# Rounding of FP4 weights with a constant from a floor and a square, added by accumulating transfers

## What was changed

The floor of the rounding constant is filled in by GpSimd as bfloat16; ScalarE makes a scaled square of the quotient instead of its absolute value; one accumulating transfer adds the square to the floor, and a second adds that sum to the quotient. VectorE then subtracts once, where it added and subtracted. The bound (the divisor) moves from GpSimd to VectorE. The wide slots of the forward stage are gone. In the distances, three groups of operations stand in another order, and TensorE waits for the copied sums later.

```diff
@@ distances, VectorE
                 for t in range(NT):
                     z_low(0, t)
-                c_low(1)
                 evac_bb(0)
                 stats(1)
+                c_low(1)
+                c_low(2)
                 scale(1)
                 for t in range(NT):
                     normalise(1, t)
                 squares(1)
-                c_low(2)
-                root(0)
                 for t in range(NT):
                     z_low(1, t)
                 evac_bb(1)
+                root(0)
+                root(1)
                 correct(0)
-                root(1)
                 c_low(3)
@@ distances, ScalarE
                 for t in range(NT):
                     z_high(1, t)
-                    if t == 0:
-                        root_square(0)
                 squared(1)
+                root_square(0)
+                inverse_root(1)
                 c_square(2)
-                inverse_root(1)
                 c_high(3)
@@ distances, TensorE, multiply
                     pe.wait_ge(zlo_ready, b * NT + NT)
-                    pe.wait_ge(bb_ready, b + 1)
                     pe.wait_ge(clo_ready, q + 1)
...
+                    pe.wait_ge(bb_ready, b + 1)
                     nc.tensor.matmul(pd[q % 2][:, :], c["ones"][0:2, :],
...
@@ slots
-WIDE = (0, 4, 8, 12, 15)
+WIDE = ()
-MAX, MUL, ADD, SUB, SCALE, INVERT = range(6)
+MAX, MUL, SUB, SCALE, BOUND, INVERT = range(6)
-    order = [(0, MAX), (1, MAX), (0, MUL)]
+    order = [(0, MAX), (1, MAX), (0, MUL), (1, MUL), (2, MAX)]
     for w in range(n):
-        order += [(w, ADD), (w + 1, MUL), (w, SUB), (w + 2, MAX), (w, SCALE)]
+        order += [(w + 2, MUL), (w + 3, MAX), (w, SUB), (w, SCALE)]
...
-                more = {ADD: 12, INVERT: 4}.get(one[1], 0)
+                more = {SUB: 60}.get(one[1], 0)
...
+FLOOR, CURVE = 1.078125 * 2.0 ** 22, 0.435 * 2.0 ** 11
+SUMS = 3
@@ Weights.vector
-        elif step == ADD:
+        elif step == SUB:
             if first:
-                dve.wait_ge(self.raised[n], g * 2 + 2)
-            nc.vector.scalar_tensor_tensor(a[:, at], p[:, at], MAGIC, a[:, at], ALU.max, ALU.add)
-        elif step == SUB:
-            nc.vector.scalar_tensor_tensor(a[:, at], p[:, at], MAGIC, a[:, at], ALU.max, ALU.subtract)
+                dve.wait_ge(self.added, 16 * (w + 1))
+            at = slice(i * PART, (i + parts) * PART)
+            nc.vector.tensor_tensor(a[:, at], self.coarse[w % SUMS][:, at], a[:, at], ALU.subtract)
@@ Weights.gpsimd
+        for w, (_, _, _, k) in enumerate(UNITS):
+            n, g, _, _ = self.of(w)
+            width, coarse = k * P, self.coarse[w % SUMS]
+            if w >= SUMS:
+                m, _, before, blocks = self.of(w - SUMS)
+                pool.wait_ge(self.scaled_ready[m], before + blocks)
+            nc.gpsimd.memset(coarse[:, 0:width], FLOOR)
+            pool.wait_ge(self.raised[n], 2 * g + 2)
+            small, nb = self.of_blocks[w % 4], width // FP4
             nc.gpsimd.tensor_scalar(small["scale"][:, 0:nb], small["max"][:, 0:nb], -WS / 6.0, -WS * 1e-12,
-                                    ALU.mult, ALU.min).then_inc(self.bounded[n], 1)
+                                    ALU.mult, ALU.min).then_inc(self.floored, 1)
+            pool.wait_ge(self.floored, w + 1)
+            pool.dma_start(coarse[:, 0:width], self.square[n][:, 0:width], accum_op=ALU.add).then_inc(self.stepped, 16)
+            pool.wait_ge(self.stepped, 16 * w + 16)
+            if w:
+                pool.wait_ge(self.added, 16 * w)
+            pool.dma_start(self.a[w % SUMS][:, 0:width], coarse[:, 0:width], accum_op=ALU.add).then_inc(self.added, 16)
@@ Weights.scalar
                 act.wait_ge(self.normal[n], g + 1)
-                nc.scalar.activation(self.q[n]["p"][:, at], self.q[n]["a"][:, at], ACT.Abs,
-                                     scale=RAISE).then_inc(self.raised[n], 1)
+                if g:
+                    act.wait_ge(self.stepped, 16 * (w - 1))
+                nc.scalar.activation(self.square[n][:, at], self.a[w % SUMS][:, at], ACT.Square,
+                                     scale=CURVE).then_inc(self.raised[n], 1)
```

More of the change, by code:

```diff
@@ L684, in _ @@
         path_room.clear(pool, gr)
-        for chunk in range(2 * CHUNKS_):
-            fill.gpsimd(pool, chunk)
+        fill.gpsimd(pool)
     @block.tensor
@@ L1213, in needs @@
         if step == INVERT:
+            made_by = [(w, BOUND, 0)]
+        if step == BOUND:
             made_by = [(w, MAX, k - 1)]
@@ L1216, in needs @@
             made_by = [(w, INVERT, 1)]
-        if step == ADD and i == 0 and w == 0:
-            made_by = [(0, MUL, k - 1)]
         if step == SUB:
-            made_by = [(w, ADD, i)]
+            made_by = [(w, MUL, k - 1)]
         if step == SCALE:
@@ L1245, in places @@
                     whole[w] = chunk >= CHUNKS_
-                    small += [(w, INVERT, half) for half in range(whole[w], 2)]
+                    small += [(w, BOUND, 0)] + [(w, INVERT, half) for half in range(whole[w], 2)]
     return held, {one: now // 4 for one, now in made.items()}, not parts and not small
@@ L1276, in __init__ @@
         self.raw = [sb(f"raw{n}", [P, D]) for n in range(2)]
-        (self.loaded, self.measured, self.bounded, self.normal, self.raised, self.scaled_ready, self.turned, self.hi,
-         self.low, self.kept) = (sem(n) for n in (
-             "loaded", "measured", "bounded", "normal", "raised", "scaled", "turned", "hi", "low", "kept"))
+        (self.loaded, self.normal, self.raised, self.scaled_ready, self.turned, self.hi, self.low, self.kept) = (
+            sem(n) for n in ("loaded", "normal", "raised", "scaled", "turned", "hi", "low", "kept"))
+        self.floored, self.stepped, self.added = (
+            es.enter_context(nc.semaphore(f"p_{name}")) for name in ("floored", "stepped", "added"))
     def room(self, es, wgu, wd):
@@ L1288, in room @@
                           for n in range(4)]
-        self.q = [dict(a=sb(f"a{n}", [P, D]), p=sb(f"p{n}", [P, D], BF16)) for n in range(2)]
+        self.a = [sb(f"a{n}", [P, D]) for n in range(SUMS)]
+        self.square = [sb(f"square{n}", [P, D], BF16) for n in range(2)]
+        self.coarse = [sb(f"coarse{n}", [P, D], BF16) for n in range(SUMS)]
         self.scaled = [sb(f"scaled{n}", [P, D]) for n in range(2)]
@@ L1319, in sync @@
             n, g, before, k = self.of(w)
-            due = -4 * (w == 0) if w < 2 else PAIR_OF[w - 2, MUL, 2 * UNITS[w - 2][3] - 1] // (CH // 2) + 1
+            due = -4 * (w == 0) if w < 2 else PAIR_OF[w - 2, MUL, 2 * UNITS[w - 2][3] - 1] // (CH // 2)
             if due != chunk:
@@ L1340, in vector @@
         nc, (n, g, before, k) = self.nc, self.of(w)
-        small, a, p, raw = self.of_blocks[w % 4], self.q[n]["a"], self.q[n]["p"], self.raw[n]
-        at, piece, nb = slice(i * PART, (i + parts) * PART), PART // FP4, k * P // FP4
+        small, a, raw = self.of_blocks[w % 4], self.a[w % SUMS], self.raw[n]
+        piece, nb = PART // FP4, k * P // FP4
         first, ends = i == 0, i + parts == 2 * k
@@ L1346, in vector @@
                 dve.wait_ge(self.loaded[n], g * 16 + 16)
[L1347 to L1350, removed]
+            nc.vector.tensor_reduce(small["max"][:, i * piece:(i + parts) * piece],
+                                    self.blocks(raw, i, parts), AX.X, ALU.max, apply_absolute_value=True)
+        elif step == BOUND:
+            nc.vector.tensor_scalar(small["div"][:, 0:nb], small["max"][:, 0:nb], (1 + 2.0 ** -23) / 6.0, 1e-12,
+                                    ALU.mult, ALU.max)
         elif step == INVERT:
             some = slice(0, nb) if whole[w] else slice(0, 4 * piece) if first else slice(4 * piece, nb)
-            dve.wait_ge(self.bounded[n], 2 * g + 2)
             nc.vector.reciprocal(small["inv"][:, some], small["div"][:, some])
@@ L1373, in vector, with gpsimd @@
                 scaled.then_inc(self.scaled_ready[n], 1)
[L1375 to L1386, removed]
-            nc.gpsimd.tensor_scalar(small["scale"][:, 0:nb], small["max"][:, 0:nb], -WS / 6.0, -WS * 1e-12,
-                                    ALU.mult, ALU.min).then_inc(self.bounded[n], 1)
+    def gpsimd(self, pool):
+        nc = self.nc
+        for w, (_, _, _, k) in enumerate(UNITS):
[7 more added lines that the diff above has]
+            small, nb = self.of_blocks[w % 4], width // FP4
+            nc.gpsimd.tensor_scalar(small["scale"][:, 0:nb], small["max"][:, 0:nb], -WS / 6.0, -WS * 1e-12,
+                                    ALU.mult, ALU.min).then_inc(self.floored, 1)
[5 more added lines that the diff above has]
+            pool.dma_start(self.a[w % SUMS][:, 0:width], coarse[:, 0:width], accum_op=ALU.add).then_inc(self.added, 16)
     def scalar(self, act, chunk, pair):
```

## The computation

```python
def _align_one(small, large):               # for each of 16 batches, 512 rows of 512
    D = sqrt(max(aa + bb - 2 * small @ large.T, 0))
    R = _dtw_cost(D)                        # r[i,j] = D[i,j] + min(up, left, diag)
    i_idx, j_idx, valid = _backtrack(R, T_small, T_large)
    return zeros.at[j_idx].add(small[i_idx] * valid)
x = x + align(ctx_1024, layernorm(x))
def fp4_quant_dequant(x):                   # blocks of 16
    scale = max(max(abs(xb)) / 6, 1e-12)
    idx = searchsorted([0.25, 0.75, 1.25, 1.75, 2.5, 3.5, 5.0], abs(xb / scale))
    return [0, 0.5, 1, 1.5, 2, 3, 4, 6][idx] * sign(xb) * scale
# gate, up: 1408 x 512, down: 512 x 1408
x = x + fp4_linear(silu(fp4_linear(z, w_gate)) * fp4_linear(z, w_up), w_down)   # z = layernorm(x)
```

## The kernel as it stood

| what | before |
|---|---|
| median of 3 runs | 605.92 us (605.85 to 606.48) |
| profiled execution, its span on the slowest core | 605.98 us, 604.2 us |
| VectorE busy | 529.7 us (88%) |
| TensorE busy | 464.5 us (77%) |
| ScalarE busy | 277.5 us (46%) |
| GpSimd busy | 117.0 us (19%) |
| weight pieces on VectorE, 63.5 to 260.5 us | 187 of 128 columns, 352 of 64 columns, 38 inversions |
| weight pieces on VectorE, 266 to 396 us | 297 of 128 columns, 15 inversions |
| last weight piece on VectorE begins | 386.3 us |
| granted TensorE clock, mean | 0.706 |

### Its profile

How to read it: one execution, slowest core, us unless ns; L and a number is a source line. 1 busy time by engine, 2 the same in 40 slices (tenths; PEclk the granted TensorE clock), 3 DMA queues, 4 the chain that set the end, 5 groups by cost and what they waited for, 6 DMA issues and landing times. The chain is left out here.

```text
span 604.2 us, 9643 instructions; the slowest of 8 cores (600.7 to 604.2 us)
## 1 busy us (share of the span) xinstructions
PE 464.5 (77%) x2311; PEld 260.7 (43%) x2311; DVE 529.7 (88%) x2634; ACT 277.5 (46%) x853; POOL 117.0 (19%) x199
## 2 busy tenths in 40 slices
PE   2686378777878777745656656677998999999997
PEld 2333255555555555522323333333443444444443
DVE  5848699999999999979999999968779879868793
ACT  2557246565555666646665656611142132222212
POOL 6512100010000000001100110022527414221121
PEclk9979555555555555555555555568999999999999
DMA  8513223222223222141111110020112414222231
GB/s 234 169 66 81 63 53 52 35 51 35 52 34 53 36 51 35 28 122 36 31 36 31 32 36 15 1 88 19 35 38 54 92 38 81 66 58 43 65 49 52
DMA packets 92790, 33.95 MB, mean 56 GB/s; under 512 B 81232, under 2 KB 81744, under 8 KB 92736
## 3 DMA queue, kind: packets, MB, share of 16 engines
q1 hardware_dynamic: 92736, 33.35, 24.8%
HBM read 20.19 MB, written 6.26 MB: 44 GB/s over the span
## 5 line engine op out<-in xcount | busy, mean ns | idle before, releaser
L709 PE MATMUL edge<-f_R,shift_back 128*128 128x2 f32 x376 | 110.3, 363 | 55.1 <-DVE f_R L666 50.5
L709 PEld LDWEIGHTS edge<-f_R,shift_back 128*128 128x128 f32 x376 | 94.1, 311 | 98.3 <-DVE f_R L666 98.3
L1931 PE MATMUL m_gu<-wgu,m_xT 128*128 128x512 f16 (+1 forms) x576 | 117.4, 365 | 0.7 <-ACT m_xT L1663 0.7
L762 ACT ACTIVATE f_u<-edge,big_edge 128x2 f32<-128x2 f32 x188 | 49.5, 263 | 84.6 <-PE edge L709 80.6
L941 DVE TENSOR_TENSOR_SCAN b_N<-codes,b_N 128x33 f16<-128x33 f16 x380 | 83.6, 220 | 0.4
L1931 PEld LDWEIGHTS m_gu<-wgu,m_xT 128*128 128x128 f16 x576 | 56.4, 99 | 60.0 <-issue 2.4
L1022 ACT ACTIVATE codes<-edge,last_edge 128x2 f16<-128x2 f32 x190 | 51.1, 270 | 52.5 <-PE edge L993 47.4
L993 PE MATMUL edge<-b_N,shift_on 128*128 128x2 f16 x190 | 35.3, 186 | 50.5 <-DVE b_N L941 43.8
L666 DVE TENSOR_TENSOR_SCAN f_R<-f_u,f_Dr 128x17 f32<-128x17 f32 x380 | 70.0, 184 | 0.8 <-issue 0.3
L1385 POOL TENSOR_SCALAR p_div<-p_max 128x32 f32<-128x32 f32 (+1 forms) x34 | 12.9, 379 | 283.6 <-DVE p_max L1347 283.6
L658 DVE TENSOR_TENSOR f_u<-f_R 128x16 f32<-128x16 f32 x380 | 65.0, 171 | 1.6 <-PEq L204 1.3
(11 more groups left out here) (226 smaller groups left out, 869.2 us busy)
## 6 DMA issues: line engine op xcount, KB each, us to landing
f_Dr<-table SPq DMA_DIRECT2D x192, 16.0 KB, 2.1
p_raw<-in_L_ffn_w_gate_dram SPq DMA_DIRECT2D x11, 256.0 KB, 2.9
p_raw<-in_L_ffn_w_up_dram SPq DMA_DIRECT2D x11, 256.0 KB, 2.9
d_xin<-in_x_dram SPq DMA_DIRECT2D x4, 512.0 KB, 7.2
d_cin<-in_ctx_dram SPq DMA_DIRECT2D x8, 256.0 KB, 10.1
table<-d_d SPq DMA_DIRECT2D x8, 256.0 KB, 2.5
m_craw<-in_ctx_dram SPq DMA_DIRECT2D x2, 1024.0 KB, 6.4
m_xin<-in_x_dram SPq DMA_DIRECT2D x8, 256.0 KB, 3.7
```

The costliest lines, as they stand in the source:

```text
L709: nc.tensor.matmul(edge[:, (s // 2) % 2, 0:2], c["shift_back"][:, :], R[:, r - 1:r + 1, CW], start=True, stop=True).then_inc(shifted, 1)
L762: nc.scalar.activation(u[:, at:at + 2, 0], edge[:, (s // 2) % 2, 0:2], ACT.Identity, bias=c["big_edge"][0:PD, 0:1]).then_inc(placed, 1)
L1931: last = nc.tensor.matmul(p_gu[side][(t + i) % 2][:, 0:k * P], xT[:, t % 2, a, kk, :], wgu[:, w, kk, o:o + k * P], start=(kk == 0 and a == ...
```

## Forecast, written ahead of the run

The prediction took VectorE to bound both stages into which the weights are packed. Gains of 12.5 (forward), 2.5 (distances) and 3 us (backward) made 18, less 2 to 3 for the edge loop: 590 us, range 583 to 600.

## On the chip

The kernel now needs 2.6% less time.

| | before | after |
|---|---|---|
| median | 605.92 us (3 runs, 605.85 to 606.48) | 590.68 us (4 runs, 589.91 to 590.99) |
| ratio of the runs | | 0.9744, 95% interval 0.9725 to 0.9763 |
| span of the profiled execution | 604.2 us | 588.1 us |
| distances, up to the first minimum of the recurrence | 63.8 us | 58.4 us |
| forward stage, first to last minimum | 195.8 us | 185.5 us |

The kernel became 15.2 us faster by the medians. The spans of the two profiled executions differ by 16.1 us: 5.4 us from the distances, 10.3 us from the forward stage, 0.4 us from the crossing, nothing from the backward stage. Slow executions, in which the cores of one die took longer at a lower granted clock or the kernel took over 1.5% more than its fastest, are left out of every figure here, among them a fourth of the kernel before (622.85 us).

A forecast was written before the change was run, and what follows sets the result against it.

The forecast's parts named there:

- Forward stage: Forward stage: 187 VectorE operations of 128 columns become 64 wide, about 67 ns less each after overlap, 12.5 us gained.
- a part of 2 to 3: Taken off the summed gain: 2 to 3 us, because the edge loop has little slack with shorter rows.
- Distances: Distances: TensorE's wait for batch 1's copied sums moves behind the third tile's products; 2.5 us gained, up to 5.
- the likeliest case: Distances: 2.5 us gained; up to 5 only if the third tile's products also keep their rate.
- Backward stage: Backward stage: 297 wide VectorE operations become some 265, about 19 short ones come; at 167 ns each, 2 to 3 us gained.
- Transfers: Backward stage: squares and two transfers in sequence fit in some 14 us between a unit's quotient and difference, tightly at last units.
- The strongest way to the other side: GpSimd queue: accumulating transfers 5 us longer make a unit about 11 us, not 9.5; kernel near 640 us; slower overall 0.13.

## Looking back

### Why the prediction was right in its total, and which step failed

It forecast 590 us, between 583 and 600, and 590.68 us was measured. That the total came so near is in part luck: the distances gave 2.9 us more than the 2.5 us in the forecast's sum, the backward stage about 3 us less.

The main cause of the gain is the columns that VectorE no longer has in the rows of the forward stage: 187 operations 128 columns wide became 64 wide, and the stage fell from 195.8 to 185.5 us. With the five wide slots per eight rows put back into the changed kernel, and everything else of the change kept, this stage took 195.8 us again and the kernel 597.67 us. The dropped addition gives nothing by itself; it leaves few enough pieces to do without wide slots. The second cause, 5.4 us, is the order of the distances: with that alone in the old kernel the time was 600.29 us against 605.98.

**Forward stage, predicted 12.5 us less a part of 2 to 3: right in mechanism, near in size, 10.3 us.** VectorE is what holds the rows there. A wide piece took 280 ns and a narrow one 210, and the 70 ns between them times 187 is 13 us. One reduction shows in the traces: VectorE's waits for the first loads of weights grew from 2.6 to 4.2 us, as the new order takes more maxima first. That leaves some 11 us against the 10.3 us measured on the slowest cores (10.8 us by the medians of the eight cores); the rest stays open. What the transfers took from it isn't shown: without them the stage was 0.7 us shorter on the slowest core, but 184.2 to 185.9 us over the cores against 184.8 to 185.5. I had put the loss down to the edge loop (a row's edge goes over TensorE and ScalarE back to VectorE), which isn't what holds this stage: of 185 edge copies in it only 19 ended 0.02 to 0.04 us before VectorE's next start.

Profiled durations overlap. Four operations of VectorE in the kernel before, a narrow and a wide piece each with the operation behind it:

```profile
213.52 0.20 DVE L1369 TENSOR_TENSOR p_scaled<-p_a,p_scale 128x64 f32<-128x64 f32 x1
213.64 0.18 DVE L658 TENSOR_TENSOR f_u<-f_R 128x16 f32<-128x16 f32 x1
213.75 0.28 DVE L1369 TENSOR_TENSOR p_scaled<-p_a,p_scale 128x128 f32<-128x128 f32 x1
213.96 0.18 DVE L666 TENSOR_TENSOR_SCAN f_R<-f_u,f_Dr 128x17 f32<-128x17 f32 x1
```

The next one starts 0.12 us after the narrow piece and 0.21 us after the wide one, so an operation occupies VectorE for some 0.08 us less than its record says, and the difference between the two forms stays. The Trainium skill, "Perfetto Trace Analysis", Optimizing Scalar/DVE Operations, says that the profiled latency is about twice the fixed access overhead of an operation, because the acknowledgement of the write overlaps with the next one. The trace agrees that they overlap: 0.20 us profiled against 0.12 us to the next start.

**Distances, predicted 2.5 us, up to 5: the term was under-sized, 5.4 us.** The products of the third tile began 2.98 us earlier, the mechanism named. The second part came in full too: they took 2.75 us instead of 5.28. TensorE had stood still for 3.92 us ahead of them and now stands 1.63 us; the granted clock between 26 and 40 us was 0.76 (of 2.4 GHz) before, and 0.50, the level of 1.2 GHz, between 31 and 37 us; after it was 1.00 throughout. The 2.53 us so gained should have stood in the likeliest case.

**Backward stage, predicted 2 to 3 us: this step failed, nothing was gained.** I read "VectorE busy 50.00 of 50 us" as VectorE being the bound, and took 50 us / 299 = 0.167 us as the price of an operation. The change took 31 wide operations out of this stage and put 17 short ones in, and the stage took 128.2 us after 128.0. With 60 of VectorE's block maxima left out on top of that the kernel took 590.74 us and the stage 128.5 us, where that price says 10 us less. With 75 wide operations fewer (the wide slots put back into the forward stage) it gave back 2 to 3 us, 0.03 to 0.04 us for each.

The price was wrong because the stage is held by the edge loop: scan, TensorE, ScalarE's copy, and VectorE two pairs of rows later. With one further copy of two columns ahead of each edge copy, and VectorE's work unchanged, the stage grew from 128.2 to 143.8 us and the kernel to 604.78 and 605.45 us. The trace of the kernel before shows it too. Of 176 edge copies between 267 and 386 us, 101 end 0.02 to 0.04 us before VectorE's next operation starts, counted in the timeline; in the forward stage it was 7 of 187. In the backward stage of the kernel after it was 106 of 175.

VectorE's work is not outside this loop. A passage took 1.35 us on average in the kernel after: 0.78 us from VectorE's start to TensorE's, with two rows and their slots, 0.51 us from there to the end of the copy, and 0.06 us until VectorE started again. With the 60 maxima left out the three were 0.74, 0.52 and 0.09 us, and the sum again 1.35. Why the shorter rows only lengthened the wait, and didn't shorten the passage, isn't shown.

Three lines from the timeline of the kernel after, TensorE, ScalarE and VectorE in turn:

```profile
322.03 0.18 PE L992 MATMUL edge<-b_N,shift_on 128*128 128x2 f16 x1 [0.24 <-DVE b_N L940]
...
322.26 0.27 ACT L1021 ACTIVATE codes<-edge,last_edge 128x2 f16<-128x2 f32 x1 [0.50 <-PE edge L992]
...
322.56 0.29 DVE L1373 TENSOR_TENSOR p_scaled<-p_a,p_scale 128x128 f32<-128x128 f32 x1
```

The copy ends at 322.53, VectorE starts at 322.56. No wait is listed, since the scan at 322.40 counts as busy until 322.62.

Part of what might have been gained in that stage was also given back. The squares of a unit (a block of 128 rows of the weights) fall into the same row pair as the taking out of an earlier unit's weights, and ScalarE's queue makes an edge copy late. The 16 rows with an inversion (VectorE's reciprocal of a unit's divisors) took 0.52 us on average, where they took 0.40 before, 1.9 us together; here is one:

```profile
273.93 0.42 ACT L1416 ACTIVATE p_square<-p_a 128x256 bf16<-128x256 f32 x1
...
274.38 0.39 ACT L1422 ACTIVATE wgu<-p_turn 128x256 f16<-128x256 f32 x1
...
274.64 0.43 ACT L1416 ACTIVATE p_square<-p_a 128x256 bf16<-128x256 f32 x1
...
274.95 0.29 ACT L1021 ACTIVATE codes<-edge,last_edge 128x2 f16<-128x2 f32 x1
...
275.27 0.35 DVE L1359 RECIPROCAL p_inv<-p_div 128x32 f32<-128x32 f32 x1
```

The copy ends at 275.24 and the inversion starts at 275.27. With the squares two pairs later such a row took 0.45 us and the kernel 589.47 us, too little to be told from the kernel after.

**Transfers, predicted to fit, tightly at the last units: right.** Without the 68 accumulating transfers the kernel took 589.75 us. They land 2.8 and 3.4 us after issue (medians). The last one landed 0.7 us ahead of its use on the slowest core; on two of the other cores VectorE waited 0.70 and 0.28 us at the last units.

**The strongest way to the other side** was a GpSimd queue that can't keep up. Its condition was that transfers take 5 us longer; the longest took 7.0 us from issue to landing on the slowest core, 4.2 us above the median of its kind, and most were near the median.

### What to carry to other kernels

An engine that is busy 100% of a stretch isn't thereby its bound where operations are short: here their records ran on for 0.08 us after the next could start, and so covered short waits. Look in the timeline for another engine's operation that ends a few hundredths of a microsecond ahead of the engine's next start, row after row; where it does, the loop is the bound, and a slot of the engine is cheap (0.04 us at most here, where the engine's own time for a wide operation is 0.21 us). So work that can be placed in either of two stages is likely to cost less in the stage that a loop holds, and an operation taken from an engine pays in full only in the stage that this engine holds.

### What the runs showed of the hardware that was not expected

TensorE's clock: in both kernels the granted clock was 1.00 between 16 and 26 us, where the first products ran. A stop of 3.92 us ahead of the third tile was followed by products at about half rate (5.28 us for 12) and a granted clock of 0.50; stops of 1.63 us in the kernel after and 1.63 us in the one with the distances alone were followed by products at full rate (2.75 us).

Accumulating transfers from GpSimd within on-chip memory ran beside the small row loads with little effect: 34 of them from bfloat16 into bfloat16 (2.8 us to landing, the longest 7.0) and 34 into float32 (3.4 us, the longest 5.2), each 128 partitions by 512 or 384 elements, raised the queues' share in the forward stage from 0.26 to 0.49, and the row loads landed in 2.2 us instead of 2.1.
